# Three fp32 words per message value, and a slot one-hot made by ScalarE, in a graph attention layer

## What was changed

Each message value held two fp32 words, whose four bf16 halves were used: the whole's upper half, its remainder's two halves, of which the lower one was written over by the third part. It now holds three fp32 words (whole, what its upper half leaves, what the upper half of that leaves), and the matmul reads the three upper halves with a step of two bf16. The slot one-hot is no longer made by one comparison on VectorE but by ScalarE: for each of five tiles the distance |slot - column| (Abs), then max(0, 1 - distance) (Relu) over all five. TensorE waits for it before the sums. The tensor that holds the slots and the messages is laid out anew to make room, and one small VectorE step ahead of the loop, which copied the slots in pairs, is gone.

```diff
@@ -119,7 +119,7 @@
     GROUP_FIRST = 256
     FULL_TILES = n_edges // P
     ROW_RING = 3
-    PLACE_STEPS = 8
+    PLACE_STEPS = 7
     ROW_TURNS = -(-NT // P)
     ROW_WHOLE = NT // P
     TAIL_SUM, TAIL_INV, TAIL_NORM, TAIL_TURN, TAIL_XT, TAIL_MM, TAIL_HIGH, TAIL_LEFT, TAIL_MID, TAIL_LOW = (
@@ -208,7 +208,8 @@
         dst_all = sb("dst_all", [P, NTP], i32)
         dst_f = sb("dst_f", [P, NTP])
         slot0 = sb("slot0", [P, NT])
-        slot = sb("slot", [P, NTP])
+        slot_msg = sb("slot_msg", [P, NTP + 2 * G * WT])
+        slot = slot_msg[:, 0:NTP]
         key = slot
         cmin = sb("cmin", [P, 2 * C])
         cred = sb("cred", [C, 2])
@@ -281,7 +282,7 @@
         q_land = sb("q_land", [P, 3 * D], bf16)
         q_win = sb("q_win", [P, 3 * D], bf16)
         sc = sb("sc", [P, 2, G * H])
-        msg = sb("msg", [P, 2, G, WT])
+        msg = slot_msg[:, NTP:].rearrange("p (u g d) -> p u g d", u=2, g=G)
         flush = sb("flush", [P, WT])
         flat_agg = agg[:, :, :].rearrange("p b d -> p (b d)")
         at_agg = 0
@@ -292,13 +293,12 @@
             return flat_agg[:, at_agg - n:at_agg]
 
         row_land = carve_agg(ROW_RING * G * P // 2).bitcast(bf16).rearrange("p (r n) -> p r n", r=ROW_RING)
-        row_cast = carve_agg(ROW_TURNS * P // 2).bitcast(bf16).rearrange("p (k n) -> p k n", k=ROW_TURNS)
-        msg_2 = [msg[:, :, :, :].rearrange("p u g d -> p (u g d)"), carve_agg(2 * G * WT)]
-        whole_2 = [m.rearrange("p (g d k) -> p g d k", g=G, k=2)[:, :, :, 0] for m in msg_2]
-        left_2 = [m.rearrange("p (g d k) -> p g d k", g=G, k=2)[:, :, :, 1] for m in msg_2]
-        halves_2 = [m.bitcast(bf16).rearrange("p (g d k) -> p g d k", g=G, k=4) for m in msg_2]
+        msg_2 = [slot_msg[:, 0:3 * G * WT], carve_agg(3 * G * WT)]
+        whole_2, left_2, low_2 = ([m.rearrange("p (g d k) -> p g d k", g=G, k=3)[:, :, :, k] for m in msg_2] for k in range(3))
+        upper_2 = [m.bitcast(bf16).rearrange("p (g d k h) -> p g d k h", g=G, k=3, h=2)[:, :, :, :, 1] for m in msg_2]
+        row_cast = (msg_2[1][:, 0:ROW_TURNS * P // 2].bitcast(bf16)
+                    .rearrange("p (k n) -> p k n", k=ROW_TURNS))
         added = carve_agg(WT)
-        slot_2 = key_2[:, 0:NT, :]
         place = base0[:, 0:1]
         slot_g = ohT[:, :, :, :].rearrange("p u g n -> p (u g n)")[:, 0:NT]
         flat_oh_b = oh_b[:, :, :, :].rearrange("p u g n -> p (u g n)").bitcast(fp32)
@@ -362,7 +362,7 @@
         s_prep_pe = sem("prep_transposed")
         s_base = sem("bases_ready")
         s_pad = sem("pad_tiles")
-        s_deg_oh, s_deg_mm = sem("deg_onehot"), sem("deg_summed")
+        s_deg_oh, s_deg_mm = sem("deg_onehot_or_L1_slot_distance"), sem("deg_summed")
         b_clear, b_oh, b_mm, b_wr = (sem("counts_clear"), sem("window_onehot"), sem("window_summed"),
                                             sem("window_written"))
         s_degsum, s_total, s_bad = sem("degree_sums"), sem("total"), sem("bad_known")
@@ -428,6 +428,7 @@
         NL = 18
         sums_half = [sem("sums1_first_half_or_L1_query_ready1"), sem("sums1_second_half_or_L1_query_ready2")]
         slots_turned, slots_cast, row_stored = n_staged, n_bn, s_kv_again
+        A.slot_distance = s_deg_oh
         A.row_ready = [A.idx_ready[0], A.idx_ready[1], s_q_again]
         A.query_ready = [A.q_ready, sums_half[0], sums_half[1]]
         A.distance, A.parts, A.left, A.joined = A.ohT_ps, A.oh32, n_split, s_again
@@ -1056,6 +1057,16 @@
                     nc.scalar.activation(whole_2[g % 2][:, :, D:WT], sc[:, g % 2, :].rearrange("p (g h) -> p g h", h=H),
                                          ACT.Exp).then_inc(a.exp, 1)
 
+                def slot_onehot(c, g):
+                    n, at = c * CG + g, c * CT + g * G
+                    for j in range(G):
+                        row = nc.scalar.activation(oh_b[:, g % 2, j, :], iota_f[:, :], ACT.Abs,
+                                                   bias=slot0[:, bass.ds(at + j, 1)], scale=-1.0)
+                    row.then_inc(a.slot_distance, 1)
+                    act.wait_ge(a.slot_distance, n + 1)
+                    both = oh_b[:, g % 2, :, :].rearrange("p g n -> p (g n)")
+                    nc.scalar.activation(both, both, ACT.Relu, bias=ones[:, 0:1], scale=-1.0).then_inc(a.oh_ready, 1)
+
                 def good_chunk(c, last=False, pair=None):
                     for g in range(CG):
                         if g + 1 < CG:
@@ -1063,6 +1074,7 @@
                         elif not last:
                             slot_columns(c + 1, 0)
                         shares(c, g)
+                        slot_onehot(c, g)
                         if pair is not None:
                             b = pair * 2
                             if g == 1:
@@ -1434,10 +1446,11 @@
                     n = c * CG + g
                     if g == 0 and not first:
                         pe.wait_ge(a.flush_ready, c)
+                    pe.wait_ge(a.oh_ready, n + 1)
                     pe.wait_ge(a.parts, n + 3)
                     for j in range(G):
                         last = nc.tensor.matmul(acc[:, 0:3 * WT].rearrange("p (d k) -> p d k", k=3), oh_b[:, g % 2, j, :],
-                                                halves_2[g % 2][:, j, :, 1:4],
+                                                upper_2[g % 2][:, j, :, :],
                                                 start=(g == 0 and j == 0), stop=(g == CG - 1 and j == G - 1))
                     last.then_inc(a.seg, 1)
 
@@ -2109,7 +2122,6 @@
                 st(V.tensor_scalar(prod[:, 0, 1:2], place, 2 * QW - 0.5, float(QW), ALU.is_ge, ALU.mult))
                 st(V.scalar_tensor_tensor(out=place, in0=place, scalar=-1.0, in1=prod[:, 0, 0:1], op0=ALU.mult, op1=ALU.add))
                 st(V.tensor_tensor(place, place, prod[:, 0, 1:2], ALU.add))
-                st(V.tensor_scalar(slot_2, slot0[:, :].unsqueeze(2).broadcast_to([P, NT, 2]), 1000.0, None, ALU.min))
                 st(V.tensor_copy(group_base, early_base))
                 assert st.n == PLACE_STEPS
                 st(V.reciprocal(dinv_in[:, 0:NH], dinv_in[:, 0:NH]))
@@ -2188,15 +2200,6 @@
                     dve.wait_ge(s_outdeg, c * (2 * OUT_PIECES) + (2 * k + 2))
                     V.tensor_tensor(outdeg[:, 0:NH], outdeg[:, 0:NH], outpart[:, :], ALU.add).then_inc(s_outdeg, 1)
 
-                def slot_onehot(c, g):
-                    n = c * CG + g
-                    dve.wait_ge(a.seg, n + 1)
-                    at = c * CT + g * G
-                    V.tensor_tensor(oh_b[:, g % 2, :, :].rearrange("p t (n k) -> p t n k", k=2),
-                                    iota_h[:, :].rearrange("p (n k) -> p n k", k=2).unsqueeze(1).broadcast_to([P, G, P // 2, 2]),
-                                    slot_2[:, bass.ds(at, G), :].unsqueeze(2).broadcast_to([P, G, P // 2, 2]),
-                                    ALU.is_equal)
-
                 def good_messages(c, g):
                     u, r, n = g % 2, g % KV_RING, c * CG + g
                     dve.wait_ge(a.exp, n + 1)
@@ -2204,14 +2207,13 @@
                     V.tensor_tensor(whole_2[u][:, :, 0:D].rearrange("p g (h d) -> p g h d", h=H),
                                     kv[:, r, :, D:2 * D].rearrange("p g (h d) -> p g h d", h=H), w,
                                     ALU.mult).then_inc(a.used, 1)
-                    slot_onehot(c, g)
                     dve.wait_ge(a.used, n + USED0 + 1)
-                    V.tensor_tensor(left_2[u], whole_2[u], halves_2[u][:, :, :, 1], ALU.subtract).then_inc(a.left, 1)
+                    V.tensor_tensor(left_2[u], whole_2[u], upper_2[u][:, :, :, 0], ALU.subtract).then_inc(a.left, 1)
 
                 def good_lows(c, g):
                     u, n = g % 2, c * CG + g
                     dve.wait_ge(a.left, n + 1)
-                    V.tensor_tensor(halves_2[u][:, :, :, 2], left_2[u], halves_2[u][:, :, :, 3], ALU.subtract
+                    V.tensor_tensor(low_2[u], left_2[u], upper_2[u][:, :, :, 1], ALU.subtract
                                     ).then_inc(a.parts, 1)
 
                 def good_reduce(c, g, lows):
```

## What the kernel has to compute

```python
Q_h = (x @ Wq + bq).reshape(N, H, D); K_h = ...; V_h = ...     # H = 8, D = 12
E = (edge_attr @ We + be).reshape(-1, H, D)
src = K_h[src_idx]; dest = Q_h[dst_idx]
score = src * dest / jnp.sqrt(D) * E
score = jnp.exp(jnp.clip(score.sum(-1, keepdims=True), -5.0, 5.0))
msg = V_h[src_idx] * score
wV = jax.ops.segment_sum(msg, dst_idx, num_segments=N)
Z = jax.ops.segment_sum(score, dst_idx, num_segments=N)
h_out = wV / (Z + 1e-06)
```

## Where the time went without the edit

| | before |
|---|---|
| median of 3 runs | 1741.56 us (1739.62 to 1745.87) |
| profiled execution, time | 1744.48 us |
| profiled execution, span | 1742.8 us |
| TensorE busy, matmuls and weight loads | 1104.3 us (63%), 826.6 us (47%) |
| VectorE busy | 1412.6 us (81%) |
| ScalarE busy | 753.2 us (43%) |
| GpSimd busy | 897.6 us (52%) |
| mean granted TensorE clock | 0.669 of full speed |

### Its profile

How to read it: one execution, slowest core, us unless ns; L and a number is a source line. 1 busy time by engine, 2 the same in 40 slices (tenths; PEclk the granted TensorE clock), 3 DMA queues, 4 the chain that set the end, 5 groups by cost and what they waited for, 6 DMA issues and landing times.

```text
span 1742.8 us, 26682 instructions
## 1 busy us (share of the span) xinstructions
PE 1104.3 (63%) x6454; PEld 826.6 (47%) x6454; DVE 1412.6 (81%) x3052; ACT 753.2 (43%) x1413; POOL 897.6 (52%) x824
## 2 busy tenths in 40 slices
PE   3788888846555565565555455555555666469987
PEld 2445555525444444454444344444443555347765
DVE  6789889738888888888887777777777887769998
ACT  5677777843222222222222333333333333248865
POOL 0000000027777777777777777777777777600000
PEclk9899999955555555555555555555555555579999
DMA  4000000025445545554555444444554455400000
GB/s 181 1 1 8 17 13 17 25 83 163 133 134 135 138 132 137 135 140 132 136 134 142 127 132 133 127 130 131 134 134 132 131 138 154 96 6 2 1 15 15
DMA packets 132223, 168.85 MB, mean 97 GB/s; under 512 B 61668, under 2 KB 102722, under 8 KB 131618
## 3 DMA queue, kind: packets, MB, share of 16 engines
q1 hardware_dynamic: 93250, 88.12, 18.2%
q0 software_dynamic: 38880, 79.68, 17.5%
HBM read 155.11 MB, written 12.58 MB: 96 GB/s over the span
## 4 chain that ended last, share of the span: by engine, by line
DVE 30%; POOL 21%; issue 16%; PE 12%; ACT 9%; DMA 7%; ACTq 2%; DVEq 1%; SPq 0%; POOLq 0%
POOL area L774 21%; DMA area<-kv_tab,dst_all 6%; ACT counts L817 4%; PE bank L1208 4%; DVE msg L2214 3%; DVE ya L2284 3%; PE bank L1483 2%; DVE area L2221 2%; DVE agg L2204 2%; DVE sc L2225 2%; DVE agg L2214 2%; DVE msg L2204 2%; ACT area L825 2%; ACTq L461 2%; DVE msg L2209 2%
## 5 line engine op out<-in xcount | busy, mean ns | idle before, releaser
L774 POOL DMA_INDIRECT area<-kv_tab,dst_all x810 | 894.1, 1104 | 620.9 <-issue 603.5
L1422 PEld LDWEIGHTS bank<-w_edge_t,ya 97*128 97x128 f32 x1620 | 355.8, 319 | 31.7 <-DMA ya<-ea_in 13.9
L1422 PE MATMUL bank<-w_edge_t,ya 97*128 97x96 f32 x1620 | 355.1, 403 | 13.3 <-DMA ya<-ea_in 13.3
L1439 PE MATMUL bank<-msg,oh_b 128*128 128x312 bf16 x405 | 119.6, 442 | 235.9 <-DVE msg L2214 235.9
L1940 DVE TENSOR_TENSOR area<-area,bank 128x480 f32<-128x480 f32 x162 | 105.8, 653 | 144.5 <-DMA area<-kv_tab,dst_all 77.3
L1439 PE MATMUL bank<-agg,oh_b 128*128 128x312 bf16 x405 | 116.1, 432 | 163.5 <-DVE agg L2214 163.5
L1056 ACT ACTIVATE agg<-sc 128x40 f32<-128x40 f32 x81 | 19.3, 239 | 404.0 <-DVE sc L2228 404.0
L1056 ACT ACTIVATE msg<-sc 128x40 f32<-128x40 f32 x81 | 19.4, 240 | 382.4 <-DVE sc L2228 382.4
L1439 PEld LDWEIGHTS bank<-msg,oh_b 128*128 128x128 bf16 x405 | 42.8, 122 | 281.8 <-DVE msg L2214 130.5
L1208 PE MATMUL bank<-area,agg 128*128 128x300 f16 x816 | 147.5, 312 | 29.7 <-ACT counts L817 19.6
L1633 DVE TENSOR_TENSOR area<-agg,key 128x1200 f16<-128x1200 f16 x204 | 149.9, 777 | 0.0
(11 more groups left out here) (241 smaller groups left out, 1931.0 us busy)
## 6 DMA issues: line engine op xcount, KB each, us to landing
ya<-ea_in SPq DMA_DIRECT2D x162, 240.0 KB, 3.1
agg<-slot_row SPq DMA_DIRECT2D x162, 157.5 KB
area<-kv_tab,dst_all POOLq DMA_INDIRECT x810
q_land<-q_tab SPq DMA_DIRECT2D x486, 7.9 KB
sum<-agg SPq DMA_DIRECT2D x3, 1261.0 KB, 12.1
kv_tab<-msg SPq DMA_DIRECT2D x25, 96.0 KB, 1.6
q_tab<-msg SPq DMA_DIRECT2D x25, 72.0 KB, 1.6
flush<-sum SPq DMA_DIRECT2D x27, 52.0 KB, 1.8
```

Of the source, the lines that this page charges most:

```text
L774: pool.indirect_dma_start(kv[:, n % KV_RING, j, :], None, kv_tab, bass.IndirectOffsetOnAxis(ap=dst_all[:, col:col + 1], axis=0)).then_inc( ...
L1422: last = nc.tensor.matmul(E_ps[u][:, j * D:(j + 1) * D], ea[0:D + 1, g % EA_RING, j * P:(j + 1) * P], w_edge_t[:, :], start=True, stop=True)
L1439: last = nc.tensor.matmul(acc[:, 0:3 * WT].rearrange("p (d k) -> p d k", k=3), oh_b[:, g % 2, j, :], halves_2[g % 2][:, j, :, 1:4], start= ...
```

## A guess before measuring

GpSimd's gathers were taken to pace all 162 groups; less stretching would cut each from 7.04 to 6.35 us, 112 us in all, less 10 us kept back: 1742 less 102 is 1640 us, range 1608 to 1700 us.

## Measured

Change in run time: +2.5%.

The changed kernel takes 1786.11 us (median of nine runs, 1778.98 to 1790.71) where the kernel before takes 1741.87 us in the same comparison: a ratio of 1.0249, 95% interval 1.0228 to 1.027. It is slower.

The account below looks back on a forecast made before the run.

Parts of the forecast that it names:

- ScalarE's cost: ScalarE's slot one-hot per group: five Abs of about 0.33 us and one Relu of 0.83 us, 2.5 us more.
- That is 4.4 us, below the new pace: ScalarE per group of the attention loop: 2.5 us more on top of 1.9 us, under the expected 6.35 us.
- The prediction's way to a slower end: ScalarE's one-hot ahead of the next slot columns: at 0.9 us per Abs, 7.2 us per group, 1773 us; slower had chance 0.06.
- the 10 us that the forecast kept back: Allowance off the 112 us gain for groups where a gather's data, a projection or ScalarE's pair work ends last.
- What bounds the loop: Attention loop, 162 groups: GpSimd's gathers set the pace, 7.04 us per group of five, almost always behind one another.
- the forecast's 0.69 us per group: Expected gain in each of the loop's 162 groups, from 7.04 to 6.35 us, by less stretching of gathers.
- The third part's new form: VectorE's L2214 with fp32 result and the operand types of L2209: 0.69 us expected in place of 1.3 us.
- What stretches the gathers: VectorE's L2214 and L2195, not L2209, hold something gathers need; stretching is 0.8 us per group, little should stay.
- The sum: Loop groups at 6.35 us: 162 times 0.69 us is 112 us, less 10 us kept back, 102 us off 1742.

## Review

### Why the prediction was wrong

The forecast was 1640 us, and 1786 us was measured. The cause of the loss: ScalarE's slot one-hot, 2.4 us of Abs and Relu per group, stands in ScalarE's order ahead of four small steps that carry the next layer's input, two node blocks (a pair) in each of eleven of the 27 chunks. VectorE waits for each of the four, for one by way of TensorE. The four waits grew from 3.3, 3.9, 1.2 and 0.7 us to 5.7, 6.2, 3.2 and 3.0 us, and a chunk with a pair from 44.8 to 52.2 us. With the one-hot moved behind those steps and nothing else changed, the kernel took 1688.5 us and the chunk 43.4 us. With the one-hot made by ScalarE in the same place and the old two words it took 1789.5 us.

- **ScalarE's cost.** One Abs of 128 columns was forecast at 0.33 us and took 0.31 us of the row of five (1.55 us); with the Relu, 2.4 us per group against a forecast of 2.5 us. The size was right. The step that failed is the next one, "That is 4.4 us, below the new pace": ScalarE's busy time was set against the pace, where an engine that takes its work in order has to be judged by who waits for what stands behind the new work. The prediction's way to a slower end had the right engine and the wrong mechanism: ScalarE's sum per group would pass the pace if one Abs cost 0.9 us, and a third of that was enough. Against the 10 us that the forecast kept back for such waits, the stages with the pairs and behind them took 67.4 us more than before (60.4 and 7.0 us).
- **What bounds the loop.** The prediction took one bound for all 162 groups: GpSimd's gathers, one behind another. That holds ahead of the pairs. There the gathers' mean in the changed kernel is 1.025 us with 0.305 us between, 30 of them 39.9 us, and a chunk takes 39.8 us. It does not hold in the chunks with pairs. In the kernel before, the gathers ran on without a break there too, but 30 of them with their gaps took 43.0 us (a mean of 1.128 us and 0.305 us) and the chunk 44.8 us. Between 1080 and 1300 us VectorE never waited for a gather, where between 440 and 900 us it had done so 57 times, 52.4 us in all. So VectorE's own order and its waits already set the pace of these chunks, the gathers only ran ahead of it in their ring of six groups, and shorter gathers could give little: with the one-hot behind the four steps the chunk lost 1.4 us, where the forecast's 0.69 us per group make 4.1 us. In the changed kernel GpSimd itself waited for VectorE's messages, 112.9 us between 1050 and 1450 us (before, 6.7 us, never over 0.3 us at a time):

```profile
POOL area L775 <- DVE agg L2207: 79.1, 23, 6.1
...
POOL area L775 <- DVE slot_msg L2207: 33.8, 23, 2.3
```

- **The third part's new form.** It was forecast at 0.69 us, like the operation of the same operand types, and took 0.85 us. The two other message operations, taken as unchanged, grew too, from 0.65 to 0.80 us and from 0.69 to 0.86 us. With three words and no work of ScalarE they stayed at 0.79 and 0.84 us, with two words and ScalarE's one-hot they were 0.65 and 0.70 us, so it is the three words.
- **What stretches the gathers.** The prediction read from three gathers that the comparison and the third part hold a gather and that the first remainder does not. Two of the three were read beside the wrong operation. The one of 1.40 us had started 0.49 us ahead of the comparison, during the message product, and ended 0.83 us after the product. The one of 0.99 us had started during the comparison, 0.10 us ahead of the remainder, and ended 0.81 us after the comparison. The rows of the kernel before that show which operation was running:

```profile
612.30 0.49 DVE L2195 TENSOR_TENSOR oh_b<-iota_h,key 128x640 bf16<-128x640 f16 x1
...
618.53 0.65 DVE L2204 TENSOR_TENSOR msg<-area,msg 128x480 f32<-128x480 f32 x1
```

  Counted over 440 to 960 us of the kernel before, all 136 gathers longer than 1.0 us had started while VectorE ran an operation with two SBUF inputs: 74 the third part, 36 the message product, 18 the comparison, 8 the first remainder. None of the 223 that started elsewhere was longer, and 63 of those had started during an operation with one input in PSUM and 71 during a reduction of 1.22 us. So three such operations stay in the changed kernel. Two rows of it, where the gather starts 0.08 us into the first remainder and ends 0.82 us after it:

```profile
711.21 0.88 DVE L2211 TENSOR_TENSOR slot_msg<-slot_msg 128x520 f32<-128x520 f32 x1
711.29 1.62 POOL L775 DMA_INDIRECT area<-kv_tab,dst_all  x1 [0.30 <-DVE slot_msg L2207]
```

  The Trainium skill, page "SBUF — State Buffer", section "SBUF: two separate sides", says that a VectorE operation with two SBUF inputs and a GpSimd operation that reads SBUF contend for one shared port pair, an exclusive lock that whichever starts first holds for its whole instruction. The trace agrees where the VectorE operation started first, by the counts above. It does not where the gather did: 66 first remainders that started under a gather, with 0.50 us or more of it to go, took 0.69 us (0.686 to 0.697), no longer than the nine others.
- **The sum.** Ahead of the pairs 0.69 us per group were forecast, and 2.0 us per chunk, 0.33 us per group, were gained. The stretching of a gather beyond 0.945 us fell from 0.14 to 0.08 us in the mean and did not go away. Even so the kernel with the one-hot out of the way took 1688.5 us, inside the range of 1608 to 1700 us; it was the waits that put the measured time outside.
- **The half of the change that pays.** Three words with the one-hot left on VectorE took 1686.6 us, as little as with the one-hot on ScalarE in a harmless place, 1688.5 us. So with three words, taking the comparison (0.49 us) off VectorE is worth nothing that shows here. The chunks ahead of the pairs are even shorter with the comparison on VectorE, 38.8 against 39.6 us, with the mean gather at 0.99 and 1.02 us. Nearly all of that lies in where the gathers start. Between 440 and 900 us, with the one-hot on ScalarE, 32 of 349 gathers started during the first remainder and took 0.53 us more than 0.945 us each. With the comparison between the message product and the remainder, 5 of 356 did, and 40 started during the comparison and took only 0.12 us more each. Why the starts fall so was not tested. With the two-word layout, moving the comparison away did shorten these chunks, from 41.8 to 40.1 us.

### What to carry to other kernels

Work that is moved to an idle engine has a place in that engine's order: list what stands behind it there and who waits for those results, in each stage, before comparing busy sums. Here work that nobody needed soon was put ahead of four answers that VectorE stood waiting for (its wait for one of them grew from 3.3 to 5.7 us), and the same instructions in another order were 98 us faster. When one engine paces a loop by a mean, cut the loop into its stages first, since the change may act on a different limit in each.

### What the runs showed of the hardware

- A gather that starts while VectorE runs an operation with two SBUF inputs ends 0.82 us after that operation when stretched (0.63 us after the 1.30 us bf16 form, 0.76 us after the message product with three words), where it takes 0.945 us alone. Of the 151 that started so between 440 and 960 us of the kernel before, 15 took no more than 1.0 us: four had started within 0.03 us of the operation's start, eleven late in it. None of the 223 gathers that started outside such an operation took more than 1.0 us.
- The step between elements matters to VectorE: the product of 480 fp32 elements took 0.65 us with its results two words apart and 0.79 us with three; the subtraction of 520, with operands and results spaced so, went from 0.70 to 0.84 us. With two words and its result written as bf16 halves, a step of four, the subtraction took 1.30 us.
- TensorE read its moving operand with a step of two bf16 nearly as fast as three of every four: a matmul of 312 columns took 456 and 443 ns after, 442 and 432 ns before, in the mean for the two message buffers.
